# Ternary weight work spread over the tiles and rounded rows transposed by DMA, in an eight-core attention plus feed-forward kernel

**Profile.** One profiled execution on the slowest core, in us unless ns is written; L12 is line 12 of the kernel. 1 busy time (PEld: TensorE's weight loads), 2 busy tenths in 40 slices (PEclk: granted clock), 3 DMA queues, 4 the chain that ended last, 5 costly groups with the idle time before them and its releaser, 6 DMA issues.

```text
span 3127.0 us, 36237 instructions; the slowest of 8 cores (3104.1 to 3127.0 us)
## 1 busy us (share of the span) xinstructions
PE 2839.0 (91%) x11714; PEld 1449.5 (46%) x11714; DVE 1622.2 (52%) x2971; ACT 974.6 (31%) x1657; POOL 76.3 (2%) x36
## 2 busy tenths in 40 slices
PE   7899798897967968968967899999999999999999
PEld 3455363553633634634525444444444444444444
DVE  3453343623444555556346458483746556473835
ACT  2524435335334244244252332221222222121210
POOL 0000000010000000100100000000000000000000
PEclk9999999998988989989978999999999999999999
DMA  7525345242442352451533522221322132222211
GB/s 224 182 81 161 81 150 148 68 161 82 144 127 68 133 174 64 152 168 47 160 109 101 191 81 62 87 83 61 102 75 88 61 104 70 80 84 70 75 61 48
DMA packets 216825, 333.39 MB, mean 107 GB/s; under 512 B 113600, under 2 KB 131264, under 8 KB 215360
## 3 DMA queue, kind: packets, MB, share of 16 engines
q1 hardware_dynamic: 174304, 217.10, 22.1%
q10 hardware_dynamic: 42336, 113.98, 11.8%
HBM read 259.72 MB, written 71.30 MB: 106 GB/s over the span
## 4 chain that ended last, share of the span: by engine, by line
PE 58%; DVE 16%; DMA 8%; ACT 7%; DVEq 5%; issue 4%; ACTq 1%; SPq 1%
PE pd L504 15%; PE pd L434 14%; PE pd L520 12%; DMA arena<-wf 6%; PE pd L373 4%; PE pd L338 4%; PE pd L388 3%; DVEq L824 3%; DVE arena L823 2%; DVE arena L721 2%; PE pd L527 2%; DVE arena L818 2%; DVE arena L822 2%; DVE arena L834 2%; ACT arena L886 1%
## 5 line engine op out<-in xcount | busy, mean ns | idle before, releaser
L504 PE MATMUL pd<-arena 128*128 128x512 bf16 x4096 | 902.1, 380 | 17.3 <-DVE arena L834 7.9
L504 PEld LDWEIGHTS pd<-arena 128*128 128x128 fp8e4 x4096 | 399.0, 98 | 511.7 <-issue 44.9
L373 PE MATMUL pd<-arena 128*128 128x512 f32 x1024 | 451.6, 602 | 8.5 <-ACT arena L947 7.7
L434 PE MATMUL pd<-arena 128*128 128x512 f32 x1024 | 451.6, 599 | 6.2 <-ACT arena L917 6.2
L1014 ACT ACTIVATE arena<-arena 128x512 f32<-128x512 f32 x256 | 161.8, 632 | 913.6 <-DVE arena L818 913.6
L520 PE MATMUL pd<-arena 128*128 128x512 fp8e4 x1792 | 392.5, 379 | 0.0
L434 PEld LDWEIGHTS pd<-arena 128*128 128x128 f32 x1024 | 299.0, 295 | 140.3 <-issue 10.6
L373 PEld LDWEIGHTS pd<-arena 128*128 128x128 f32 x1024 | 197.3, 194 | 254.4 <-issue 253.6
L818 DVE TENSOR_TENSOR arena<-pd,arena 128x512 f32<-128x512 f32 x256 | 176.0, 688 | 200.4 <-PE pd L504 196.6
L520 PEld LDWEIGHTS pd<-arena 128*128 128x128 bf16 x1792 | 175.3, 98 | 209.9
L834 DVE TENSOR_TENSOR arena<-pd,arena 128x512 f32<-128x512 f32 x256 | 176.2, 688 | 52.3 <-ACT arena L1014 52.3
(11 more groups left out here) (105 smaller groups left out, 2134.0 us busy)
## 6 DMA issues: line engine op xcount, KB each, us to landing
arena<-wf ACTq DMA_DIRECT2D x192, 512.0 KB, 4.3
arena<-gu SPq DMA_DIRECT2D x256, 256.0 KB, 2.6
arena<-x SPq DMA_DIRECT2D x64, 512.0 KB, 4.9
vs<-arena SPq DMA_DIRECT2D x32, 512.0 KB, 3.0
arena<-vs SPq DMA_DIRECT2D x128, 128.0 KB, 3.2
f1s<-arena SPq DMA_DIRECT2D x32, 512.0 KB, 3.0
arena<-f1s SPq DMA_DIRECT2D x32, 512.0 KB, 5.3
out<-arena SPq DMA_DIRECT2D x32, 512.0 KB, 3.7
```

What stands on the lines that cost most here:

```text
L373: mm = T.matmul(pd[:, 512 * e:512 * (e + 1)], wq[:, k, 128 * c:128 * (c + 1)], xnT[:, k, :], start=(k == 0), stop=(k == 7))
L434: mm = T.matmul(BK(6 + h)[:, :], lhsT, wo[:, c, 512 * h:512 * (h + 1)], start=(c == 0), stop=(c == 7))
L504: mm = T.matmul(BK((2 * n + m) % 5)[:, :], gur[n % RG][:, 1024 * m + 128 * k:1024 * m + 128 * (k + 1)], kqT[i % 2][:, k, :], start=(k == 0 ...
```

**Old kernel.**

| what | value |
|---|---|
| time, median of three runs | 3125.91 us |
| the profiled execution's own time | 3128.89 us |
| its span on the slowest core | 3127.0 us |
| TensorE busy | 2839.0 us (91%) |
| VectorE busy | 1622.2 us (52%) |
| ScalarE busy | 974.6 us (31%) |
| GpSimd busy | 76.3 us (2%) |
| TensorE busy from 1700 to 3100 us of the span | 1373.11 of 1400 us |

**Reference program.**

```python
xn = layernorm(x)                                  # x: 4 x 8192 x 1024
# attention over the 16 heads of one token (not over tokens)
q  = xn @ Wq + bq
kv = (xn @ Wdown + bdown) @ Wup + bup              # latent width 256
att = softmax(einsum('bthd,btgd->bthg', q, k) / 8)
attn = einsum('bthg,btgd->bthd', att, v).reshape(B, T, D) @ Wout + bout
# feed-forward with ternary weights and 8-bit rows
def weight_quant(w):                               # w_gate, w_up, w_down: 4096 x 1024 each
    scale = 1.0 / clip(mean(abs(w)), 1e-5)
    return clip(round(w * scale), -1, 1) / scale
def act_quant(x):
    scale = 127 / clip(max(abs(x), axis=-1), 1e-5)
    return round(x * scale) / scale
bitlinear = lambda x, w: act_quant(x) @ weight_quant(w).T
ffn = bitlinear(silu(bitlinear(xn, w_gate)) * bitlinear(xn, w_up), w_down)
out = x + attn + ffn
```

**Patch.** Weight work: the absolute sums now fill tiles 0 to 2 (32 steps each: 4, 4 and 3 between the query evictions, one after each of eight mixing steps, the rest at the end). The ternary steps fill tiles 3 to 7 (20, 19, 19, 19, 19) and are two comparisons on VectorE that write the 8-bit block directly, nine of them ahead of the query eviction. GpSimd issues all weight loads and stores in place of ScalarE.

Rounded rows: they are stored as rows, and the second stage loads each tile with a transposing DMA. `kq_tr` on TensorE and `kt_evac` on VectorE go away. As the rounded rows lie in the key buffer, the key evictions wait for these stores.

Around it: the first transposes wait for the identity alone; `exp(1)` follows the transposes' evictions; the bias product moves from tile 0 to the last tile, and the bias is added by GpSimd to the rows as the second stage reads them back.

```diff
-WPT = NW * 2 // NT
+NTA = 3
+WA = NW // NTA
-WQ = 5
+GAPS = (4, 4, 3)
+WB0 = (0, 0, 0, 0, 20, 39, 58, 77, 96)
# SyncE
+        def kq_load(n):
+            E.dma_start_transpose(out=kqT[n % 2], in_=kqs_h[TILE * n:TILE * (n + 1), :]).then_inc(ld_kt[n % 2], 16)
         def kq_store(n, p):
-            E.wait_ge(sem["v_kt"], 4 * n + p + 1)
-            E.dma_start(out=kqs_h[n].rearrange("q (k t) -> q k t", t=TILE)[:, :, 128 * p:128 * (p + 1)],
-                        in_=kst[p % 2].rearrange("q (k t) -> q k t", t=128)).then_inc(st_kq[p % 2], 16)
+            E.wait_ge(sem["v_kq"], 4 * n + p + 1)
+            t0 = TILE * n + 128 * p
+            E.dma_start(out=kqs_h[t0:t0 + 128, :], in_=kqb[p]).then_inc(sem["st_kq"], 16)
# TensorE
-        T.wait_ge(sem["ld_c"], 16 * N_CONST)
+        T.wait_ge(sem["ld_id"], 16)
-            if i == NT // 2:
+            if i == NTA:                       # now after q_pair(0)
                 T.wait_ge(sem["v_op"], 8 * i)
                 T.wait_ge(sem["v_red"], 1)
                 T.matmul(PD[3][:, 0:3], ones[:, :], wsc[:, 0:3], start=True, stop=True).then_inc(sem["t_sum"], 1)
-            if i < NT - 1:
-                for p in range(4):
-                    kq_tr(i + 1, p)
# VectorE
-            ts(s, s, wsc[:, 6 + m:7 + m], 1.0, ALU.mult, ALU.min)
-            V.drain()
-            ts(s, s, -1.0, C23, ALU.max, ALU.add)
+            ts(wlow, w, wsc[:, 9 + m:10 + m], None, ALU.is_lt)
+            if cb >= 2:
+                V.wait_ge(st_w[cb % 2], 16 * (cb // 2))
+            V.drain()
+            V.scalar_tensor_tensor(w8[cb % 2], w, wsc[:, 6 + m:7 + m], wlow, ALU.is_gt, ALU.subtract, saturate=False)
             V.drain().then_inc(sem["v_w"], 1)
+            if i < NT - 1:
+                V.wait_ge(sem["st_kq"], 64 * (i + 2))
# ScalarE
                 if c2 < 3:
-                    for w in range(WQ):
-                        w_chunk(c0 + WQ * c2 + w)
+                    w_abs(i, 4 * c2, 4 * c2 + GAPS[c2])
             exp(0)
-            exp(1)
             if i < NT - 1:
                 for m in range(4, 8):
                     xt_evac(i + 1, m)
+            exp(1)
# GpSimd
+        for c in range(2 * NW):
+            if NW <= c - 2:
+                cb = c - 2 - NW
+                G.wait_ge(sem["v_w"], cb + 1)
...
+                G.dma_start(out=dst, in_=w8[cb % 2].bitcast(BF16)).then_inc(st_w[cb % 2], 16)
+            elif c >= 2:
+                G.wait_ge(sem["a_w"], c - 1)
+            G.dma_start(out=wst[c % 2], in_=wf_h[c % NW]).then_inc(ld_w[c % 2], 16)
```

More of the change, by code:

```diff
@@ L30 @@
 DJ = (17, 22, 27)
-WQ = 5
-WE = WPT - 3 * WQ
+GAPS = (4, 4, 3)
+WB0 = (0, 0, 0, 0, 20, 39, 58, 77, 96)
 def build_nc():
@@ L53, in build_nc @@
     td8_h = nc.dram_tensor("td8", [NJ, 128, 512], BF16, kind="Internal").ap()
-    kqs_h = nc.dram_tensor("kqs", [NT, 128, 8 * TILE], BF16, kind="Internal").ap()
+    kqs_h = nc.dram_tensor("kqs", [TOK, D], BF16, kind="Internal").ap()
     f1s_h = nc.dram_tensor("f1s", [TOK, D], F32, kind="Internal").ap()
@@ L77, in build_nc @@
     mxs = en(nc.sbuf_tensor("mxs", [128, 32], F32))
-    ARW = 51712
+    ARW = 52224
     ar = en(nc.sbuf_tensor("arena", [128, ARW], F32))
@@ L96, in build_nc @@
     kq0 = A_(41984, 512).bitcast(BF16)
-    kst = [A_(42496 + 512 * s, 512).bitcast(BF16) for s in range(2)]
     xo = [A_(43520 + 1024 * s, 1024) for s in range(2)]
@@ L103, in build_nc @@
     w8 = [A_(51200 + 256 * s, 256).bitcast(FP8) for s in range(2)]
+    wlow = A_(51712, 512).bitcast(BF16)
     ktmp = [KT[:, 1024 * p:1024 * (p + 1)] for p in range(4)]
@@ L116, in build_nc @@
     sil = [A_(46592 + 512 * s, 512) for s in range(2)]
-    Mx = A_(47616, 512)
-    dg = A_(48128, 512)
+    Mx = A_(43008, 512)
+    dg = A_(51200, 512)
     Rb = A_(48640, 512)
@@ L126, in BK @@
         return PD[i // 2][:, 512 * (i % 2):512 * (i % 2) + 512]
-    SEMS = ("ld_c", "ld_wd", "ld_wq", "ld_wu", "ld_wo", "ld_x0", "ld_x1", "ld_x2", "ld_x3",
+    SEMS = ("ld_id", "ld_c", "ld_wd", "ld_wq", "ld_wu", "ld_wo", "ld_x0", "ld_x1", "ld_x2", "ld_x3",
             "ld_xo0", "ld_xo1", "ld_v0", "ld_v1", "ld_v2", "ld_v3", "st_v",
-            "st_kq0", "st_kq1", "st_f0", "st_f1", "ld_w0", "ld_w1", "st_w0", "st_w1",
-            "t_lat", "t_q", "t_v", "t_k", "t_tk", "t_tx", "t_qk", "t_av", "t_op", "t_bo", "t_sum",
+            "st_kq", "st_f0", "st_f1", "ld_w0", "ld_w1", "st_w0", "st_w1",
+            "t_lat", "t_q", "t_v", "t_k", "t_tx", "t_qk", "t_av", "t_op", "t_bo", "t_sum",
             "a_lat", "a_v", "a_q", "a_k", "a_xt", "a_rstd", "a_exp", "a_at", "a_w",
-            "v_init", "v_stat", "v_xn", "v_kq", "v_kt", "v_q", "v_k", "v_hd", "v_pt", "v_op", "v_bo", "v_red", "v_sw",
-            "v_w", "p_f1",
+            "v_init", "v_stat", "v_xn", "v_kq", "v_q", "v_k", "v_hd", "v_pt", "v_op", "v_bo", "v_red", "v_sw",
+            "v_w", "p_f",
             "ld_g0", "ld_g1", "ld_g2", "ld_g3", "ld_g4", "ld_g5", "ld_g6", "ld_g7",
@@ L142, in build_nc @@
     ld_v = [sem[f"ld_v{s}"] for s in range(4)]
-    st_kq = [sem[f"st_kq{s}"] for s in range(2)]
     st_f = [sem[f"st_f{s}"] for s in range(2)]
@@ L150, in build_nc @@
     st_o = [sem[f"st_o{s}"] for s in range(4)]
-    N_CONST = 6
+    N_CONST = 5
     def bc_sg(i):
@@ L191, in f1_store @@
             t0 = tok0(i, idx)
-            E.wait_ge(sem["p_f1"], 4 * i + idx + 1)
+            E.wait_ge(sem["v_op"], 8 * i + 2 * idx + 2)
             E.dma_start(out=f1s_h[t0:t0 + 128, :], in_=xo[idx % 2]).then_inc(st_f[idx % 2], 16)
@@ L208, in v_load @@
                 E.dma_start(out=vr[:, xh, :, :], in_=src).then_inc(ld_v[u % 4], 16)
+        for p in range(4):
+            kq_store(0, p)
         for b in range(4):
@@ L214, in _ @@
             v_load(0, u)
-        for p in range(4):
-            kq_store(0, p)
         for c in range(8):
@@ L235, in _ @@
                 E.wait_ge(sem["t_q"], 4 * NT)
+                E.wait_ge(sem["st_kq"], 64 * NT)
                 for s in range(2):
-                    E.wait_ge(st_kq[s], 16 * 2 * NT)
                     E.wait_ge(st_w[s], 16 * 32)
-                for s in range(2):
-                    E.dma_start(out=kqT[s].rearrange("p k t -> p (k t)"), in_=kqs_h[s]).then_inc(ld_kt[s], 16)
+                kq_load(0)
+                kq_load(1)
                 for n in range(RG):
@@ L285, in _ @@
                 E.wait_ge(sem["t_gu"], NJ * (i + 1))
-                E.dma_start(out=kqT[i % 2].rearrange("p k t -> p (k t)"), in_=kqs_h[i + 2]).then_inc(ld_kt[i % 2], 16)
+                kq_load(i + 2)
         o_store(4 * NT - 5)
@@ L296, in _ @@
     def _(T):
[L297 to L310, removed]
         def xn_tr(n, m):
@@ L317, in xn_tr @@
                 T.wait_ge(sem["a_xt"], 8 * n + m - 3)
[L318 to L325, removed]
+            elif n > 0:
+                T.wait_ge(sem["v_kq"], 4 * n + 4)
+                if n == 1:
+                    T.wait_ge(sem["a_v"], 8)
+                else:
+                    T.wait_ge(sem["a_at"], 8 * (n - 1))
+                    T.wait_ge(sem["v_op"], 8 * (n - 1))
             bank = BK(4 + m % 4)
@@ L430, in out_proj @@
                     T.wait_ge(sem["a_v"], 8 * (i + 1) + 7 + h)
+                else:
+                    T.wait_ge(sem["v_bo"], 1)
+                if i == 0 and n == 0:
+                    T.wait_ge(sem["ld_wo"], 16 * 8)
                 j = OPJ[idx]
@@ L446, in _, with bias_fold @@
             if i == 0:
-                for p in range(4):
-                    kq_tr(0, p)
+                T.wait_ge(sem["ld_c"], 16 * N_CONST)
+            if i == NTA:
+                T.wait_ge(sem["v_op"], 8 * i)
+                T.wait_ge(sem["v_red"], 1)
+                T.matmul(PD[3][:, 0:3], ones[:, :], wsc[:, 0:3], start=True, stop=True).then_inc(sem["t_sum"], 1)
             q_pair(1)
             q_pair(2)
-            if i < NT - 1:
-                for p in range(4):
-                    kq_tr(i + 1, p)
             q_pair(3)
[L455 to L462, removed]
             for c2 in range(4):
                 k_pair(c2)
+            def bias_fold(h):
+                if h == 0:
+                    T.wait_ge(sem["v_op"], 8 * i)
+                for c in range(8):
+                    mm = T.matmul(BK(6 + h)[:, :], bias[:, 18 + c:19 + c].broadcast_to([128, 128]),
+                                  wo[:, c, 512 * h:512 * (h + 1)], start=(c == 0), stop=(c == 7))
+                mm.then_inc(sem["t_bo"], 1)
             if i < NT - 1:
@@ L469, in _ @@
             qk(1)
+            if i == NT - 1:
+                bias_fold(0)
             if i < NT - 1:
@@ L480, in _ @@
                     values(i + 1, u)
+                if u == 0 and i == NT - 1:
+                    bias_fold(1)
                 if u >= 4:
@@ L594, in xn_first, with w_tern, w_run @@
             V.drain().then_inc(sem["v_xn"], 1)
-        def w_clip(cb):
-            if cb < 0:
-                return
+        def w_tern(cb):
             m = cb // 32
```

(99 more changed lines are left out.)

**Effect.** The kernel now needs 6.2% less time.

The changed kernel took 2930.22 us (median; 2929.62 to 2933.95) against 3125.91 us: a ratio of 0.9376, 95% interval 0.9355 to 0.9398, or about 195 us less.

The account below looks back on a forecast made before the run. The prediction took TensorE to bound both stages, held up once per attention tile. Gains of 160, some 20 and about 5 us, less 5 to 10 us, gave about 180 us: 2945 us, range 2885 to 3030.

Parts of the forecast that it names:

- main step: In attention, weight steps ahead of ScalarE's query evictions hold up TensorE's key products, 16 us in tile 3, 39 in tile 4.
- About 10 us each in tiles 0 to 3 and 30 us each in tiles 4 to 7: Attention, between query and key products: gain from fewer weight steps ahead of the evictions and no TensorE transposes, 160 us.
- to the first key product: Attention, from the first query product: 71 us in tile 3, 94 us in tile 4, against 55 us of query work.
- 5 to 8 us of gap stay per tile: Attention, before the key products: gap left by loads that GpSimd issues and by VectorE making both comparisons, 5 to 8 us.
- The last tile and the start of the feed-forward stage 20 us more: Last tile, key and score products after a wait at low clock, and feed-forward start: some 20 us more gain.
- The start about 5 us: Start of the kernel: a gain of about 5 us.
- The sum of the weights 5 to 10 us: Tile 3, between two query products: the sum of the weights is now waited for, a loss of some 5 to 10 us.
- The strongest way to a slower kernel: Second stage: transposing loads take ten times 5.6 us, weight loads queue behind, costing 190 us; chance of slower 0.05.

**Why the prediction was right.**

The forecast was 2945 us; the kernel took 2930 us. Its main step holds: most of the gain comes from taking weight steps away from in front of the query evictions. TensorE's key products wait until the query products are evicted, that is copied out of the memory that TensorE writes, and before the change fifteen of a tile's 24 weight steps, each with a load of 4.3 us through two buffers, stood ahead of the last eviction. With eleven or nine ahead, the time from the first query product to the first score product fell from 787.5 to 609.5 us over the eight tiles. 127 us of this are idle time of TensorE. With fifteen steps put ahead again, and all else as in the changed kernel with plain loads, which took 2933 us, the kernel took 3067 us: 134 of the 195 us were lost by the number of steps ahead alone.

Point by point:

- "About 10 us each in tiles 0 to 3 and 30 us each in tiles 4 to 7", 160 us: measured 49 and 129 us, 178 in all. The 49 already has the stop for the sum of the weights taken off, 9.9 us in tile 3, which gained just 2.4 us; the forecast had that as a term of its own. The sizes were close, partly by luck: 14 us of the 49 is the product for the bias, 13.90 us of TensorE work between the query and key products of tile 0, which the forecast did not count. It moved to the last tile, where TensorE's idle time after the first score product fell from 18 to 10 us and the rest of the tile grew by only 2.9 us. The transposes of the rounded rows left 22 us more of TensorE work, and 16 us are query and key products that ran shorter at a higher granted clock (0.84 before and 1.00 after in tile 4), which the forecast named and did not price.
- The two distances that the forecast read as "to the first key product", 71 us in tile 3 and 94 us in tile 4, go to the second; the first stood at 57.7 and 87.8 us. Of the 16 and 39 us that these distances are longer than four query products, and that the forecast called weight work, 11 and 29 us are waits; the rest is the first key product, the transposes of the rounded rows and, in tile 4, query products that ran longer (58 us for 55).
- "5 to 8 us of gap stay per tile": less stayed. The four query products, four key products and the transposes before the scores are some 70 us of TensorE work, and four of the eight tiles took 72.0 to 72.8 us.
- The cause of the wait in tiles 4 to 6 was named only in part. The forecast put all of it on ScalarE's evictions; the waits put most of it, 76.3 us, on TensorE standing at the transposes of the rounded rows until VectorE, behind twelve clip steps, had rounded them. Both waits hang on the same chain of weight steps. With the transposes gone and the weight work as before, the kernel gained 0.5% (interval 0.3 to 0.7%) and the wait for ScalarE's evictions grew from 58.6 to 129.2 us. So the forecast priced the right cause although the first row of the waits pointed elsewhere.
- The transposes were not idle weight once the weight work had moved: with the weight work changed and the transposes kept, the kernel took 2992 to 2995 us, some 60 us more than with both (46 by the span of core 0, 2978.4 us). Alone, taking them away is worth some 17 us. Each part hid some of the other, so their single gains (135 to 149, and 17 to 19) do not add up to 195.
- "The last tile and the start of the feed-forward stage 20 us more": this term failed. Tile 7's shorter time to the scores was already in the 30 us; its rest took 2.9 us more, with the bias product in it, and the feed-forward stage 1.2 us more. In its place stand 23.7 us in the rest of tiles 0 to 6, which the forecast did not have: the latent product waits 20.3 us less for ScalarE's evictions of the transposed `xn` (5.6 us per tile before, 2.7 after), which now come ahead of `exp(1)`, and runs 10.6 us shorter (113.2 to 102.6 us); the sum of the weights, some 8 us with its wait, has left the end of tile 3. Against these stand the output products, which wait 9.3 us more and run 6.5 us longer. No run moved `exp(1)` alone.
- "The start about 5 us": it came out 3.2 us longer. The first transposes did start at 12.0 instead of 17.9 us, but the latent product then waited 4.3 us for its weights, which landed 23.5 us after their issue where they had taken 18.5.
- The sum: up to the scores 178 us came for the 150 to 155 that the forecast gives with the stop for the sum of the weights taken off, and outside of it 16 us, from another place, for 25. The two misses have opposite signs, so part of the agreement of the total (195 against about 180 us) is luck.
- "The sum of the weights 5 to 10 us": 9.9 us, once.
- The strongest way to a slower kernel, transposing loads that take ten times as long, did not happen: 6.3 us against 5.6, and with plain loads in their place, which landed after 5.0 us, the time is the same (0.9361 against 0.9376 of the kernel before, intervals overlapping). The Trainium skill, "Advanced Engine Details and Errata", section "X-Bar Transpose (TRN2)", states that transposing DMAs are as fast as regular ones on this chip; the kernel's time agrees with that, the loads themselves only nearly (6.3 against 5.0 us).

Of the two ways in which the weight work changed, the place and number of the steps is the larger: with the ternary blocks computed as before (two clips on VectorE, rounding on ScalarE) in the new places, the kernel took 2964 to 2970 us, some 33 us more than the changed kernel with the same plain loads (2933 us), and kept five sixths of the gain.

**What to carry to other kernels.**

A background stream of work that shares engines with a chain cost here by how many of its steps stood ahead of the chain's next link, not by its total: VectorE got busier here (1622 to 1679 us) and the kernel 195 us faster. A row of the waits tells which wait came last, not what removing it gives; ask what the next instruction in order would then wait for, and if it hangs on the same chain, price the chain. Moving work of fixed length to a stretch where its engine waits anyway can be a gain of most of its length (14 us left tile 0 here, and the last tile grew by 2.9), so look for it in the diff as well; no run here moved it alone.

**What the runs showed of the hardware.**

A sum on GpSimd and an operation of VectorE that reads both operands from SBUF held each other up. In the feed-forward stage after the change (start us, us, instruction):

```profile
1822.65 2.35 POOL L1012 TENSOR_TENSOR arena<-arena 128x1024 f32<-128x1024 f32 x1 [29.04 <-DMA arena<-f1s]
1824.03 1.52 DVE L781 TENSOR_TENSOR arena<-arena 128x512 f32<-128x512 f32 x1
...
1855.11 2.35 POOL L1012 TENSOR_TENSOR arena<-arena 128x1024 f32<-128x1024 f32 x1 [30.10 <-DMA arena<-f1s]
1855.14 2.85 DVE L781 TENSOR_TENSOR arena<-arena 128x512 f32<-128x512 f32 x1
```

The running maximum on VectorE takes 0.68 us otherwise. Here it ends 0.5 us after GpSimd's sum, whenever it began: 1825.55 after 1825.00, 1857.99 after 1857.46, and so in all 24 pairs in which the sum began first. As 0.5 us is most of the maximum's own 0.68, it did most of its work once the sum was over. In the three pairs in which the maximum began first, the sum took 2.8 us for 2.35. Over the stage this is 26.7 us of VectorE's time (196.2 against 169.5 us for the same 248 instructions), and it costs the kernel next to nothing, as the stage is 1.2 us longer. The Trainium skill, "SBUF — State Buffer", section "SBUF: two separate sides", describes an exclusive lock on a port pair that the two engines share, taken also by a VectorE operation with two SBUF inputs against a GpSimd operation that reads SBUF; by that rule the trace agrees.

The issue of a transposing DMA holds SyncE's queue for longer than that of a plain one. The issues of the rounded rows' loads after the change, and of the plain loads in their place (duration ns min/median/max):

```profile
L180 SPq DMA_TRANSPOSE arena<-kqs x8: 4036/4236/6261, 1470.1 to 2511.6; - x8
```

```profile
L180 SPq DMA_DIRECT2D arena<-kqs x8: 332/382/422, 1469.1 to 2504.9; - x8
```

That is 4.2 against 0.38 us per issue. Nothing is seen to wait for it here; what it would do to a queue that feeds a tight ring of buffers, no run shows.
